# Evicting the attention's output with ScalarE alone, in a new order of steps

### Which function is being tuned?

```python
def _L0_gnn_ref(x, wq, wk, wm, bm):          # x: (32, 256, 512), wm: (256, 256)
    q = jnp.einsum('c,bcn->bn', wq, x)
    k = jnp.einsum('c,bcn->bn', wk, x)
    scores = q[:, None, :] + k[:, :, None]
    scores = jnp.where(scores > 0, scores, NEG_SLOPE * scores)
    att = jax.nn.softmax(scores, axis=-1)
    agg = jnp.einsum('bcn,bmn->bcm', x, att)
    out = jnp.einsum('oc,bcm->bom', wm, agg) + bm[None, :, None]
    return jax.nn.relu(out)
...
h = jnp.maximum(_layernorm(x, axis=-1), 0.0)
x = x + _L0_gnn_ref(h, L0_gnn_wq, L0_gnn_wk, adj, L0_gnn_bm)
```

### Which lines change?

ScalarE evicts all four tiles, one after the other, as their reciprocals come; VectorE's step OM is gone. TensorE waits for two of ScalarE's tiles ahead of each half of OT. The lists of steps are ordered anew on every engine.

```diff
-        om_act = signal("om_act", 2)
-        om_dve = signal("om_dve", 2)
+        om_act = signal("om_act", 4)
...
                 for k in range(2):
-                    pe.wait_ge(om_act[s], om_act.at(j, k + 1))
-                    pe.wait_ge(om_dve[s], om_dve.at(j, k + 1))
+                    pe.wait_ge(om_act[s], om_act.at(j, 2 * k + 2))
...
-            def out_even(s, j, layer, k):
-                act.wait_ge(rs_done[s], rs_done.at(j, 2 * k + 1))
-                act.activation(om[s][:, 2 * k, :], bank[s][2 * k][:, 0:C], ACT.Copy,
-                               scale=rs[s][:, 2 * k:2 * k + 1]).then_inc(om_act[s], 1)
+            def out_rows(s, j, layer, k):
+                for mt in (2 * k, 2 * k + 1):
+                    act.wait_ge(rs_done[s], rs_done.at(j, mt + 1))
+                    act.activation(om[s][:, mt, :], bank[s][mt][:, 0:C], ACT.Copy,
+                                   scale=rs[s][:, mt:mt + 1]).then_inc(om_act[s], 1)
...
-            def out_odd(s, j, layer, k):
-                mt = 2 * k + 1
-                dve.wait_ge(rs_done[s], rs_done.at(j, mt + 1))
-                dve.tensor_scalar(om[s][:, mt, :], bank[s][mt][:, 0:C], rs[s][:, mt:mt + 1], None,
-                                  ALU.mult).then_inc(om_dve[s], 1)
```

Of the lists, the loop's stretches around OT and QK, TensorE's and then VectorE's:

```diff
-            a1Y1 b0AT0 b0AT1 b0AT2 b0AT3 A0QA b0OT A0AH0 A0AH1 a2S b1T A0QK b1G0 b1G1 b1L0 b1L1 a3T b1GG a3G0
+            b0AT1 b0AT2 b0AT3 A0QA b0OT A0AH0 A0AH1 a2S b1T A0QK b1G0 b1G1 b1L0 a3T b1L1 b1GG a3G0 a3G1 a3L0
...
-            b1V2 b1V3 a3Y0 a3Y1 b1Y0 b1Y1 A0AT0 A0AT1 A0AT2 A0AT3 B0QA A0OT b2S B0AH0 B0AH1 A1T B0QK A1G0 A1G1
+            a3Y0 a3Y1 b1Y0 b1Y1 A0AT0 A0AT1 A0AT2 A0AT3 B0QA A0OT B0AH0 b2S B0AH1 A1T B0QK A1G0 A1G1 A1L0 b3T
...
-            A0BS0 A0BS1 A0ST a1Y0 a1Y1 A0N a2BS0 A0H0 a2BS1 a2ST A0H1 b0RS b0OM0 b0OM1 a2N a2H0 b0X0 b0X1 b1BS0
+            A0BS0 A0BS1 A0ST a1Y0 a1Y1 A0N a2BS0 a2BS1 a2ST A0H0 b0RS A0H1 a2N a2H0 A0QM b0X0 b0X1 b1BS0 b1BS1
...
-            b2BS0 b2BS1 b2ST b2N A0RS A0OM0 A0OM1 b2H0 b2H1 A0X0 A0X1 A1BS0 A1BS1 A1ST B0QM A1N B0AH0 B0AH1 A1T0
+            b2N A0RS b2H0 b2H1 A0X0 A0X1 A1BS0 A1BS1 A1ST b2S0 A1N B0QM B0AH0 B0AH1 A1T0 A1T1 b2S1 b3BS0 b3BS1
```

More of the change, by code:

```diff
@@ L43 @@
         "head": """
[L44 to L52, removed]
-        "loop": """
-            a1Y1 b0AT0 b0AT1 b0AT2 b0AT3 A0QA b0OT A0AH0 A0AH1 a2S b1T A0QK b1G0 b1G1 b1L0 b1L1 a3T b1GG a3G0
-            a3G1 a3L0 a3L1 a3GG a3GL b1GL a3TG a3V0 a3TL a3RL b1TG b1V0 b1TL b1RL b1V1 a3V1 a3KT a3V2 a3V3 b1KT
-            b1V2 b1V3 a3Y0 a3Y1 b1Y0 b1Y1 A0AT0 A0AT1 A0AT2 A0AT3 B0QA A0OT b2S B0AH0 B0AH1 A1T B0QK A1G0 A1G1
-            A1L0 b3T A1L1 b3G0 b3G1 b3L0 b3L1 b3GG b3GL b3TG A1GG A1GL b3V0 b3TL b3RL A1TG A1V0 A1TL A1RL A1V1
-            b3V1 b3KT b3V2 b3V3 A1KT A1V2 A1V3 b3Y0 b3Y1 A1Y0""",
@@ L59 @@
-        "tail": """
[L60 to L67, removed]
+            W0WU W0SQ0 W0MR W0SQ1 W0AD W0SQ2 W0SQ3 W1SQ0 W1MR W1SQ1 W0LT0 a0QA a0AH0 W0LT1 W1SQ2 W1SQ3 W2TU
@@ new lines @@
+            a0AH1 W2MR W3PR0 a0QK W3PR1 W1LT0 W3PR2 W3PR3 W1LT1 W4SQ0 W3MR W4SQ1 a0AT0 W4SQ2 a0AT1 W4SQ3 W5SQ0
+            W4MR a0AT2 W4LT0 a0AT3 W4LT1 W5SQ1 W5SQ2 W5SQ3 W6TU a0OT W5MR W7PR0 W5LT0 W7PR1 a1T W7PR2 W7PR3
+            W5LT1 a1G0 a1G1 W6MR a1L0 a1L1 a1GG a1GL a1TG a1V0 a1TL a1RL b0QA b0AH0 a1V1 b0AH1 a1KT a1V2 a1V3
+            b0QK a1Y0 a1Y1 b0AT0 b0AT1 a2S b0AT2 b0AT3 b0OT A0QA A0AH0 A0AH1 b1T a3T A0QK b1G0 b1G1 b1L0 a3G0
+            a3G1 a3L0 a3L1 a3GG a3GL a3TG a3V0 a3TL b1L1 a3RL b1GG a3V1 b1GL b1TG b1V0 b1TL a3KT b1RL a3V2 a3V3
@@ new lines @@
+            b1V1 a3Y0 a3Y1 b1KT b1V2 b1V3 A0AT0 A0AT1 b1Y0 b1Y1 B0QA A0AT2 A0AT3 A0OT B0AH0 B0AH1 b2S A1T B0QK
+            A1G0 A1G1 A1L0 A1L1 b3T A1GG b3G0 b3G1 b3L0 b3L1 b3GG b3GL b3TG A1GL b3V0 b3TL b3RL A1TG A1V0 A1TL
+            A1RL A1V1 b3V1 b3KT b3V2 b3V3 A1KT A1V2 A1V3 b3Y0 b3Y1 A1Y0 A1Y1 B0AT0""",
+        "loop": """
+            b0AT1 b0AT2 b0AT3 A0QA b0OT A0AH0 A0AH1 a2S b1T A0QK b1G0 b1G1 b1L0 a3T b1L1 b1GG a3G0 a3G1 a3L0
+            a3L1 a3GG a3GL a3TG b1GL a3V0 a3TL a3RL b1TG b1V0 b1TL b1RL b1V1 a3V1 a3KT a3V2 a3V3 b1KT b1V2 b1V3
+            a3Y0 a3Y1 b1Y0 b1Y1 A0AT0 A0AT1 A0AT2 A0AT3 B0QA A0OT B0AH0 b2S B0AH1 A1T B0QK A1G0 A1G1 A1L0 b3T
+            A1L1 b3G0 b3G1 b3L0 b3L1 b3GG b3GL A1GG b3TG A1GL b3V0 b3TL b3RL A1TG A1V0 A1TL A1RL A1V1 b3V1 b3KT
+            b3V2 b3V3 A1KT A1V2 A1V3 b3Y0 b3Y1 A1Y0 A1Y1 B0AT0""",
@@ new lines @@
+        "tail": """
+            b0AT1 b0AT2 b0AT3 A0QA b0OT A0AH0 A0AH1 a2S b1T A0QK b1G0 b1G1 b1L0 b1L1 a3T b1GG a3G0 a3G1 a3L0
+            a3L1 a3GG a3GL b1GL a3TG a3V0 a3TL a3RL b1TG b1V0 b1TL b1RL b1V1 a3V1 a3KT a3V2 a3V3 b1KT b1V2 b1V3
+            a3Y0 a3Y1 b1Y0 b1Y1 A0AT0 A0AT1 A0AT2 A0AT3 A0OT B0QA b2S B0AH0 A1T B0AH1 A1G0 A1G1 B0QK b3T A1L0
+            A1L1 b3G0 b3G1 b3L0 b3L1 b3GG b3GL b3TG A1GG A1GL b3V0 b3TL b3RL A1TG A1V0 A1TL A1RL b3V1 A1V1 b3KT
+            b3V2 b3V3 A1KT A1V2 A1V3 b3Y0 b3Y1 A1Y0 A1Y1 B0AT0 B0AT1 B0AT2 B0AT3 B0OT A2S B1T B1G0 B1G1 B1L0 A3T
+            B1L1 A3G0 A3G1 A3L0 A3L1 A3GG A3GL B1GG B1GL B1TG B1V0 B1TL B1RL A3TG B1V1 A3V0 A3TL A3RL B1KT B1V2
+            B1V3 B1Y0 B1Y1 B2S A3V1 A3KT A3V2 A3V3 B3T B3G0 B3G1 B3L0 B3L1 B3GG B3GL B3TG B3V0 B3TL B3RL B3V1
+            A3Y0 B3KT B3V2 B3V3 A3Y1 B3Y0 B3Y1""",
@@ L87 @@
-        "tail": """
[L88 to L95, removed]
+            W0C W0CO W0AD a0H0 a0H1 W0HI W0LW0 a0QK W1CO W2CO W0LW1 a0AH0 a0AH1 a0UV a0EV0 W1LW0 W1HI W3CO a0EV1
@@ new lines @@
+            W1LW1 a0EH0 W3HI W0EX a0EV2 a0EH1 a0EV3 W4CO a0EH2 a0EH3 W4LW0 W4HI W4LW1 a0OM0 a0OM1 W5CO W6CO
+            a0AT0 a0AT1 b0H0 b0H1 W5HI a1T0 a1T1 W5LW0 W7CO W5LW1 a1G0 a1G1 W7HI a1L0 a1L1 a1CG a1CL b0QK a1EG
+            a1KL b0AH0 b0AH1 a1V0 a1KT a1V1 b0UV b0EV0 b0EV1 b0EH0 b0EV2 b0EH1 a2H0 b0EV3 a2H1 b0EH2 b0EH3 A0H0
+            A0H1 b0OM0 b0OM1 b0AT0 b0AT1 A0QK A0AH0 A0AH1 b1T0 b1T1 a3T0 a3T1 b1G0 A0UV b1G1 A0EV0 a3G0 B0H0
+            A0EV1 A0EH0 a3G1 A0EV2 B0H1 a3L0 A0EH1 a3L1 A0EV3 a3CG a3CL a3EG b1L0 b1L1 b1CG a3KL a3V0 b1CL b1EG
@@ new lines @@
+            a3KT a3V1 b1KL A0EH2 b1V0 b1KT b1V1 a3ST A0EH3 B0QK A0OM0 A0OM1 b2H0 b2H1 A0AT0 A0AT1 B0AH0 B0AH1
+            A1T0 A1T1 A1G0 A1G1 B0UV B0EV0 A1L0 b3T0 b3T1 A1L1 B0EV1 B0EH0 B0EV2 B0EH1 A1CG B0EV3 B0EH2 b3G0
+            b3G1 b3L0 b3L1 b3CG b3CL b3EG A1CL b3KL A1EG A1KL A1V0 b3V0 b3KT b3V1 B0EH3 A1KT A1V1 b3ST""",
+        "loop": """
+            A0H0 A0H1 b0OM0 b0OM1 a2H0 A0QK b0AT0 b0AT1 a2H1 A0AH0 A0AH1 b1T0 b1T1 b1G0 b1G1 a3T0 a3T1 A0UV
+            A0EV0 A0EV1 b1L0 A0EH0 A0EV2 A0EH1 a3G0 a3G1 a3L0 a3L1 b1L1 A0EV3 A0EH2 a3CG a3CL a3EG B0H0 b1CG
+            b1CL a3KL A0EH3 b1EG b1KL b1V0 B0H1 a3V0 a3KT a3V1 b1KT b1V1 b2H0 a3ST A0OM0 A0OM1 B0QK b2H1 A0AT0
+            A0AT1 B0AH0 B0AH1 A1T0 A1T1 B0UV B0EV0 A1G0 b3T0 b3T1 A1G1 A1L0 B0EV1 B0EH0 B0EV2 B0EH1 B0EV3 b3G0
+            b3G1 b3L0 B0EH2 b3L1 A1L1 b3CG b3CL B0EH3 A1CG A1CL b3EG b3KL A1EG b3V0 A1KL A1V0 b3KT b3V1 A1KT
+            A1V1 b3ST""",
@@ new lines @@
+        "tail": """
+            A0H0 A0H1 b0OM0 b0OM1 A0QK a2H0 b0AT0 b0AT1 A0AH0 a2H1 A0AH1 b1T0 b1T1 b1G0 A0UV A0EV0 b1G1 b1L0
+            b1L1 A0EV1 a3T0 a3T1 A0EH0 A0EV2 A0EH1 A0EV3 a3G0 a3G1 a3L0 b1CG a3L1 a3CG a3CL A0EH2 b1CL B0H0 a3EG
+            a3KL b1EG b1KL b1V0 a3V0 A0EH3 b1KT a3KT a3V1 b1V1 a3ST B0H1 b2H0 b2H1 A0OM0 A0OM1 A0AT0 A0AT1 B0QK
+            A1T0 A1T1 B0AH0 B0AH1 b3T0 b3T1 A1G0 B0UV B0EV0 B0EV1 b3G0 A1G1 A1L0 b3G1 B0EH0 B0EV2 B0EH1 b3L0
+            b3L1 b3CG A1L1 b3CL b3EG A1CG A1CL b3KL b3V0 A1EG b3KT A1KL A1V0 A1KT B0EV3 b3V1 A1V1 B0EH2 B0EH3
+            b3ST B0OM0 B0OM1 A2H0 B0AT0 B0AT1 A2H1 B1T0 B1T1 B1G0 B1G1 B1L0 A3T0 A3T1 A3G0 A3G1 A3L0 A3L1 B1L1
+            A3CG A3CL B1CG B1CL B1EG B1KL B1V0 B1KT A3EG B1V1 B2H0 B2H1 A3KL A3V0 A3KT A3V1 B3T0 B3T1 B3G0 B3G1
+            B3L0 B3L1 B3CG B3CL B3EG B3KL B3V0 B3KT B3V1 A3ST B3ST""",
@@ L98 @@
         "head": """
[L99 to L108, removed]
@@ L109 @@
-            B0E3 A1L0 A1L1 b3L1 b3DG b3DL A1DG A1DL b3RW b3RL b3BG A1RW b3K A1RL A1BG A1K A1V0 b3V0 b3KT b3V1
-            A1KT A1V1 B0E4 b3Y0 b3Y1""",
-        "loop": """
-            A0BS0 A0BS1 A0ST a1Y0 a1Y1 A0N a2BS0 A0H0 a2BS1 a2ST A0H1 b0RS b0OM0 b0OM1 a2N a2H0 b0X0 b0X1 b1BS0
-            b1BS1 b1ST a2H1 A0QM b1N A0AH0 A0AH1 b1T0 b1T1 a2S0 a2S1 B0BS0 a3BS0 a3BS1 a3ST A0Q B0BS1 B0ST b1G0
-            b1G1 a3N a3T0 a3T1 A0E0 A0E1 A0E2 A0E3 b1L0 a3G0 a3G1 a3L0 B0N a3L1 b1L1 a3DG a3DL b1DG b1DL a3RW
-            a3RL a3BG b1RW a3K b1RL b1BG b1K a3V0 a3KT a3V1 B0H0 B0H1 b1V0 b1KT b1V1 a3Y0 a3Y1 A0E4 b1Y0 b1Y1
-            b2BS0 b2BS1 b2ST b2N A0RS A0OM0 A0OM1 b2H0 b2H1 A0X0 A0X1 A1BS0 A1BS1 A1ST B0QM A1N B0AH0 B0AH1 A1T0
-            A1T1 b2S0 b2S1 b3BS0 b3BS1 b3ST B0Q b3N b3T0 b3T1 b3G0 B0E0 A1G0 A1G1 b3G1 B0E1 B0E2 b3L0 b3L1 b3DG
-            B0E3 A1L0 A1L1 A1DG b3DL A1DL b3RW b3RL b3BG A1RW b3K A1RL A1BG A1K b3V0 b3KT b3V1 A1V0 A1KT A1V1
-            B0E4 b3Y0 b3Y1""",
@@ L120 @@
-        "tail": """
```

(44 more changed lines are left out.)

11 lines of the change are left out of this document (5 added, 6 removed).

### What did one profiled run look like?

The page is one execution under the profiler, slowest core; times in us unless marked ns, Lnnn a source line. Parts: engine busy times, 40 slices in busy tenths (PEclk is TensorE's granted clock), DMA queues, the critical chain, the costliest instruction groups (busy, mean ns, idle before and its releaser), DMA issues.

```text
span 1961.9 us, 36621 instructions
## 1 busy us (share of the span) xinstructions
PE 1904.8 (97%) x14598; PEld 1405.6 (72%) x14598; DVE 1588.9 (81%) x4411; ACT 961.4 (49%) x1894; POOL 147.3 (8%) x206
## 2 busy tenths in 40 slices
...
DMA packets 23738, 44.82 MB, mean 23 GB/s; under 512 B 2704, under 2 KB 2960, under 8 KB 23568
## 3 DMA queue, kind: packets, MB, share of 16 engines
...
## 4 chain that ended last, share of the span: by engine, by line
PE 74%; DVE 18%; ACT 3%; issue 2%; POOL 2%; POOLq 0%; DVEq 0%
PE bank_a L615 13%; PE bank_b L615 12%; PE bank_b L680 8%; PE bank_a L680 8%; PE bank_a L637 6%; PE bank_b L637 6%; PE bank_b L497 4%; DVE stats_a L1002 3%; PE bank_a L497 2%; PE bank_b L797 1%; PE bank_a L653 1%; PE bank_a L557 1%; PE bank_a L558 1%; PE bank_b L653 1%; DVE xs_b L1176 1%
## 5 line engine op out<-in xcount | busy, mean ns | idle before, releaser
L680 PE MATMUL bank_a<-w_vo_h,hT_a 128*128 128x512 f16 x512 | 168.0, 379 | 0.0
L680 PE MATMUL bank_b<-w_vo_h,hT_b 128*128 128x512 f16 x512 | 167.9, 379 | 0.0
L615 PE MATMUL bank_b<-hT_b,w_grav_h 128*128 128x256 f16 x704 | 127.0, 274 | 0.9 <-ACT hT_b L869 0.9
L615 PE MATMUL bank_a<-hT_a,w_lang_h 128*128 128x256 f16 x704 | 127.9, 273 | 0.0
L615 PE MATMUL bank_b<-hT_b,w_lang_h 128*128 128x256 f16 x704 | 126.1, 273 | 0.0
L615 PE MATMUL bank_a<-hT_a,w_grav_h 128*128 128x256 f16 x704 | 125.7, 272 | 0.0
L615 PE MATMUL bank_b<-hT_b,w_grav_l 128*128 128x256 f16 x448 | 104.5, 274 | 0.8 <-DVE hT_b L1086 0.8
L615 PE MATMUL bank_a<-hT_a,w_grav_l 128*128 128x256 f16 x448 | 103.5, 272 | 0.0
L615 PE MATMUL bank_b<-hT_b,w_lang_l 128*128 128x256 f16 x448 | 103.0, 273 | 0.0
L615 PE MATMUL bank_a<-hT_a,w_lang_l 128*128 128x256 f16 x448 | 103.0, 272 | 0.0
L680 PE MATMUL bank_a<-w_vo_l,hT_a 128*128 128x512 f16 x256 | 97.0, 379 | 0.0
...
## 6 DMA issues: line engine op xcount, KB each, us to landing
...
```

Source lines behind the costliest of these rows:

```text
L615: mm = pe.matmul(to, block, hT[s][part][:, dt, :], start=part == 0 and e == 0 and n == 0, stop=part == 1 and n == DT - 1, skip_group_check ...
L680: mm = pe.matmul(bank[s][1 + half][:], hT[s][a][:, dt, half * P:(half + 1) * P], w[b][:, dt, :], start=dt == 0 and a == b, stop=dt == DT - ...
```

### How long did it take before?

| | before |
|---|---|
| median of three runs | 1963.32 us (1963.2 to 1964.47) |
| time of the profiled execution | 1963.62 us |
| span of its trace | 1961.9 us |
| PE busy | 1904.8 us, 97% |
| DVE busy | 1588.9 us, 81% |
| ACT busy | 961.4 us, 49% |
| POOL busy | 147.3 us, 8% |
| PE busy from 280 to 1700 us of the span | 1397.74 of 1420 us |
| its granted clock there | 1.00 of full speed |

### What happened to the run time?

The kernel needs nearly the same time, 0.21% more.

The changed kernel took 1967.86 us, the median of 22 runs (1965.19 to 1971.9), against 1963.63 us for the kernel before in 22 runs (1962.39 to 1964.79). The ratio is 1.0021, with a 95% interval of 1.0015 to 1.0027: 4.2 us slower, where 10.7 us had been forecast. The profiled execution took 1968.24 us, its span is 1966.0 us.

A forecast was written before the change was run, and what follows sets the result against it. TensorE, busy for 97% of the span, was taken to bound the kernel. Longer waits at the transposes summed as 16 x 0.45 + 16 x 0.3 = 12 us; the forecast was 1974 us, 8 times in 10 between 1964 and 1981 us.

The forecast's parts named there:

- the cost at the transposes: TensorE's wait for the attention's scaled output, before eight transposes: 0.45 us more per sample a, about 0.3 per b, 12 us.
- the other named wait: Line 540 (QK): its wait, 9.6 us on each side, comes of a ScalarE and VectorE eviction chain that stays.
- VectorE is rid of 64 evictions, some 27 us of its work, but it is off TensorE's path at nearly every step: VectorE's work across the kernel: some 27 us of evictions removed, with no gain from this counted in the 12 us sum.
- one gain from the order: Sample b's reciprocals on VectorE: taken ahead of another step, they give back 0.1 to 0.2 us.
- The way named to the other side: Line 540's waits mostly vanish, output's grow under half the count: near 1957 us; faster by over 0.2% had chance 0.15.

### Why the prediction named the way and missed the size

**The main cause.** The kernel became slower because ScalarE makes in a row the four evictions that two engines made side by side: 1.57 us from the first start to the last end in place of 1.07, right ahead of transposes whose place in TensorE's list is fixed. That costs TensorE 10.7 us over the 32 samples. With the new evictions alone, in the old order of steps, the kernel took 1977.47 us, 14.5 more than the kernel before; with the new order alone, but for one step, it took 1962.69, no different. The changed kernel is only 4.2 us slower, since the new order gives back some 10 of the 14.5 us. The work taken off VectorE, which is off in both, is worth nearly 7 us more: with VectorE kept as busy as before the changed kernel took 1974.67 us.

**Right: the cost at the transposes.** The forecast said 0.45 us more for each sample a and 0.3 for each sample b, 12 us in all. The traces show 0.38 and 0.26, 10.7 us over the 32 samples. It took the sizes from the durations of before: evictions 0.37 us apart, and the second half of the transposes waiting for the fourth. The evictions ran at that pace: one takes 475 ns in the trace, and (1.57 - 0.475) / 3 = 0.365 us lies between two starts. The Trainium skill (ScalarE: Activation LUTs, in its section What ACT_TABLE_LOAD costs) gives 186 ns and 0.833 ns a column for an ACTIVATE, some 93 ns more for each operand that is a pointer to a [128,1] column, as the scale is here, and an overlap of 93 ns between neighbours; an estimate from these figures of the Trainium skill is 492 ns for one, and one every 399 ns. This case's trace roughly agrees. The 12 us would have given 1975.3 us; the 1974 us forecast are 1.3 lower without a term for it, and that their 10.7 us over the kernel before equal the measured cost at the transposes is luck.

**Right: the other named wait stays.** The forecast left the waits of the step QK (it turns the small query and key columns into rows), 9.6 us on each side, as they were; they are 8.8 and 8.3 us.

**Wrong: the step "VectorE is rid of 64 evictions, some 27 us of its work, but it is off TensorE's path at nearly every step".** This is where the size was lost: the sum had nothing for the freed time (23 us by the busy times), and it was worth nearly 7 us. The waits that the forecast went by were the matmuls', where the wait for layer 2's low piece of sample a hardly shows (0.6 us). Among the waits of the weight loads it stood with 7.7 us, nearly half a microsecond in each pass, and VectorE reached that piece only behind two evictions of b's output. Without them it fell to 1.1 us. When two reductions of a constant were put on VectorE where the evictions had been, so that it stayed as busy as before, that wait came back with 11.8 us and the kernel took 1974.67 us, 6.8 more than the changed kernel and about what had been forecast (its 10.7 us at the transposes are the same; some 3 us gained in the tail and as much lost elsewhere cancel). The Trainium skill (Perfetto Trace Analysis, Optimizing Scalar/DVE Operations) says that offloading to Scalar may make sense if DVE is saturated. Here DVE was busy for 81% and the move lost time in all, so a busy share alone did not settle it; what counted was which wait of TensorE each eviction stood ahead of.

**Not in the prediction: what the order has to mend.** The forecast counted one gain from the order, 0.1 to 0.2 us on sample b from taking its reciprocals earlier. With the new evictions in the old order, b's transposes cost 0.5 us more each, not 0.26; taking the reciprocals ahead of another step of VectorE brought the kernel from 1977.47 to 1973.94 us. And four evictions in a row also hold up what ScalarE does behind them: it came late to the other sample's high pieces, and so to the eviction of a's own turned output and a's layer norm. Moving one high piece ahead of the evictions brought the kernel on from 1973.94 to 1970.71 us. A move on TensorE that only let it do other work during that stop gained nothing (1977.47 us): the stop came back at the next step that needed the same chain. The new order of the last pair's steps, the tail, gives back about 3 us more by the traces: from the last transposes to the end the changed kernel needs 94.4 us, and 97.3 with the old order put back there. By the times (1967.86 and 1969.41 us, with overlapping intervals) this is not shown.

**The way named to the other side** was that VectorE's freed time and the new order would take most of QK's waits, and the time end near 1957 us. Freed time and order did give back more than half of the cost, but at other waits.

**What stays open.** The parts do not add up to the last microsecond. In the profiled execution the changed kernel is already 2.9 us behind the kernel before at the second transposes of sample a; two other kernels whose steps up to there are the same or nearly so (with the old tail, and with VectorE kept busy) were 0.2 and 0.6 us behind. So the first pairs vary between executions, and the changed kernel's times scatter more (1965.19 to 1971.9 us) than those of before (1962.39 to 1964.79). What makes them vary was not tried.

### What carries over to other kernels?

Before calling an engine off the path, read the waits of TensorE's weight loads as well as of its matmuls, and look behind each removed instruction for the next one on that engine that TensorE waits for. When evictions are moved onto one engine, what that engine does behind them moves too, so the order has to be made anew with the change and priced with it: here the order was worth 10 us with the new evictions and, in sum, nothing with the old. A wait filled with other work is a gain only if the chain behind it isn't waited for again a step later.

### What did the runs show that had not been expected?

A wait can stand almost wholly on the weight load: in the kernel before, for layer 2's low piece of a, the loads' list has 7.7 us in 15 waits and the matmuls' list 0.6 us in one.
